# Eight of sixteen token tiles turned by transposing DMA, a reordered first stage, and a halved step 13

## The edit

`xnb` gets four buffers. Tiles 0 to 7 are turned by TensorE as before, in a new order of the first stage: the statistics of four tiles, then their copies, with tiles 2 and 3 turned into the qkv groups' PSUM banks. Tiles 8 to 15 are turned by 64 DMAs that transpose a 128x128 bf16 block each from `xnb` into `xnT`, in SyncE's queue; the blocks of tokens 2 and 3 wait on their semaphores. Weight pieces 0 to 5 follow x tiles 1 to 6. Projection step 13 is done in two parts of 512. The first three groups behind qkv wait for their own bank instead of for all qkv evictions.

```diff
@@ -23,6 +23,7 @@
 SCALE = float(HD) ** -0.5
 NCOMP = 8
 NXT = 7
+NPET = 8
 NRING = 8
 NQKV = 96
 NH = 128
@@ -53,7 +54,7 @@
     return [(h - 107) // 4] if h >= 107 and (h - 107) % 4 == 0 else []
 
 
-LAST_PARTS = [(14, 0, 512), (14, 512, 512), (15, 0, 512), (15, 512, 256), (15, 768, 256)]
+LAST_PARTS = [(13, 0, 512), (13, 512, 512), (14, 0, 512), (14, 512, 512), (15, 0, 512), (15, 512, 256), (15, 768, 256)]
 
 
 def group_order():
@@ -95,17 +96,19 @@
     return 24 + (c - 2) * 12 + comp * 4 + tb
 
 
+TURNED = {(0, 2): (4, 5), (0, 3): (6,), (0, 4): (7,)}
+SCALED = {(0, 1): (4, 5), (0, 2): (6,), (0, 3): (7,), (0, 4): (8,), (0, 5): (9,), (1, 1): (10,), (1, 2): (11,),
+          (1, 4): (12,), (1, 5): (13,), (2, 1): (14,), (2, 2): (15,)}
+
+
 def turned_behind(tb, i):
 
-    return 4 * tb + 4 + i if i < 4 and tb < 3 else None
+    return TURNED.get((tb, i), ())
 
 
 def scaled_ahead(tb, i):
 
-    t = 4 * tb + {1: 6, 2: 7, 4: 8, 5: 9}.get(i, NT)
-    if tb == 0:
-        t = {0: 5, 2: 6, 3: 7, 4: 8, 5: 9}.get(i, NT)
-    return t if t < NT else None
+    return SCALED.get((tb, i), ())
 
 
 def build_program():
@@ -153,7 +156,7 @@
     es_q.close()
     Fg = sb(es_g, "Fg", [128, NC, 2, 1024], BF16)
     xt = sb(es_x, "xt", [128, NXT, CM], F32)
-    xnb = sb(es_x, "xnb", [128, 2, CM], BF16)
+    xnb = sb(es_x, "xnb", [128, 4, CM], BF16)
     es_x.close()
     xre = sb(es_r, "xre", [128, 8, 1024], F32)
     es_r.close()
@@ -175,8 +178,11 @@
 
         return slot("p", 13)[:, 0:n] if at == 768 else slot("p", p)[:, at:at + n]
 
-    def aux_bank(i):
-        return aux[:, (i % 2) * 512:(i % 2) * 512 + 512]
+    def tile_bank(t):
+
+        if t in (2, 3):
+            return qkv_bank(t).bitcast(BF16)
+        return aux[:, (t % 2) * 512:(t % 2) * 512 + 512].bitcast(BF16)
 
     def sem(name):
         return es0.enter_context(nc.semaphore(name))
@@ -195,6 +201,7 @@
     xn_ok = sem("xn_ok")
     tr_pe = sem("tr_pe")
     tr_out = sem("tr_out")
+    turn_in = [sem(f"turn_in{i}") for i in range(4)]
     w_in = [sem(f"w_in{i}") for i in range(NRING)]
     qkv_pe = sem("qkv_pe")
     qkv_out = sem("qkv_out")
@@ -232,7 +239,14 @@
             e.dma_start(out=xt[:, t % NXT, :], in_=x_h[nn, rows, :]).then_inc(x_in[t % NXT], 16)
             if t == 3:
                 e.dma_start(out=bt[:], in_=bt_h).then_inc(bt_in, 16)
-        e.wait_ge(tr_pe, NT)
+            if t == 14:
+                turn_tile(e, NPET)
+        for t in range(NPET + 1, NT):
+            turn_tile(e, t)
+        e.wait_ge(tr_pe, NPET)
+        e.wait_ge(xn_ok, NT)
+        for i in range(4):
+            e.wait_ge(turn_in[i], 256)
         for p in range(8):
             load_rows(e, p)
         e.wait_ge(a_ok, 1)
@@ -250,16 +264,22 @@
                 e.dma_start(out=abuf[hh * 64:hh * 64 + 64, j % 2, :],
                             in_=aw_h[n // 2, n % 2, 2 * c + hh].rearrange("m b -> (m b)").unsqueeze(0).broadcast_to(
                                 (64, 2048))).then_inc(ab_in[j % 2], 16)
-        for p in range(14):
+        for p in range(13):
             store_rows(e, p)
             if p < 8:
                 load_rows(e, p + 8)
         for i, (p, at, n) in enumerate(LAST_PARTS):
-            e.wait_ge(out_ok, 15 + i)
-            e.dma_start(out=out_h[7, :, (p - 14) * 1024 + at:(p - 14) * 1024 + at + n],
-                        in_=outs[:, p - 14, at:at + n]).then_inc(o_done[p - 14], 16)
+            e.wait_ge(out_ok, 14 + i)
+            e.dma_start(out=out_h[p // 2, :, (p % 2) * 1024 + at:(p % 2) * 1024 + at + n],
+                        in_=outs[:, p % 2, at:at + n]).then_inc(o_done[p % 2], 16)
         e.wait_ge(o_done[0], 16 * 9)
-        e.wait_ge(o_done[1], 16 * 10)
+        e.wait_ge(o_done[1], 16 * 11)
+
+    def turn_tile(e, t):
+        e.wait_ge(xn_ok, t + 1)
+        for k in range(KC):
+            e.dma_start(out=xnT[:, k, t * 128:(t + 1) * 128], in_=xnb[:, t % 4, k * 128:(k + 1) * 128],
+                        transpose=True).then_inc(turn_in[t % 4], 16)
 
     def load_rows(e, p):
         e.dma_start(out=xre[:, p % 8, :],
@@ -283,11 +303,11 @@
 
         def tile_transposes(t):
             e.wait_ge(xn_ok, t + 1)
-            if t >= 2:
+            if t >= 4:
                 e.wait_ge(tr_out, t - 1)
-            bank = aux_bank(t).bitcast(BF16)
+            bank = tile_bank(t)
             for k in range(KC):
-                tr = e.transpose(bank[:, k * 128:(k + 1) * 128], xnb[:, t % 2, k * 128:(k + 1) * 128], ident[:])
+                tr = e.transpose(bank[:, k * 128:(k + 1) * 128], xnb[:, t % 4, k * 128:(k + 1) * 128], ident[:])
             tr.then_inc(tr_pe, 1)
 
         def qkv_matmuls(c, comp, tb):
@@ -317,6 +337,7 @@
         def slot_wait(kind, at):
             g = GROUP_AT[kind, at] - 3
             if g < 0:
+                e.wait_ge(qkv_out, NQKV - 6 + 2 * (g + 3) + 2)
                 return
             kind, at = GROUPS[g]
             if kind == "c":
@@ -342,14 +363,15 @@
             return mm
 
         def last_matmuls():
-            i = PIECE_AT["p", NC - 1]
-            weight_wait(i)
             for p, at, n in LAST_PARTS:
+                i = PIECE_AT["p", p // 2]
+                if p == 14 and at == 0:
+                    weight_wait(i)
                 if at == 768:
                     e.wait_ge(gate_ok, 14)
                 elif at == 0:
                     slot_wait("p", p)
-                ps, tok = last_part(p, at, n), (p - 14) * 1024 + at
+                ps, tok = last_part(p, at, n), (p % 2) * 1024 + at
                 for k in range(KC):
                     mm = e.matmul(ps, weight(i)[:, k, :], attnT[:, k, tok:tok + n],
                                   start=(k == 0), stop=(k == KC - 1))
@@ -357,18 +379,21 @@
 
         e.wait_ge(const_ok, 6)
         e.wait_ge(warm_ok, 1)
-        warm_up(18)
+        warm_up(28)
         for t in range(4):
             tile_transposes(t)
-            warm_up(4 if t < 3 else 6)
+            warm_up((5, 5, 1, 3)[t])
         for tb in range(4):
-            e.wait_ge(tr_out, 4 * tb + 4)
+            if tb < 2:
+                e.wait_ge(tr_out, 4 * tb + 4)
+            else:
+                for i in range(4):
+                    e.wait_ge(turn_in[i], 128 * (tb - 1))
             for i in range(6):
                 if tb == 0:
                     weight_wait(i)
                 qkv_matmuls(i // 3, i % 3, tb)
-                t = turned_behind(tb, i)
-                if t is not None:
+                for t in turned_behind(tb, i):
                     tile_transposes(t)
         for c in range(2, NC):
             for comp in range(3):
@@ -379,7 +404,6 @@
                         chunk_scores(0)
                     if (comp, tb) == (1, 2):
                         chunk_scores(c - 1)
-        e.wait_ge(qkv_out, NQKV)
         for h in range(NH):
             half_matmuls("s", h, xnT).then_inc(s_pe, 1)
             if h == 0:
@@ -388,9 +412,9 @@
             for oc in proj_after(h):
                 if oc == 0:
                     e.wait_ge(av_ok, 32)
-                if oc < NC - 1:
-                    half_matmuls("p", 2 * oc, attnT).then_inc(proj_pe, 1)
-                    half_matmuls("p", 2 * oc + 1, attnT).then_inc(proj_pe, 1)
+                for p in (2 * oc, 2 * oc + 1):
+                    if p < 13:
+                        half_matmuls("p", p, attnT).then_inc(proj_pe, 1)
         last_matmuls()
 
     def scalar_program(e):
@@ -400,9 +424,11 @@
 
         def normalize(t):
             e.wait_ge(rs_ok, t + 1)
-            if t >= 2:
-                e.wait_ge(tr_pe, t - 1)
-            e.activation(xnb[:, t % 2, :], xt[:, t % NXT, :], AF.Identity, scale=rstd[:, t:t + 1],
+            if NPET <= t - 4:
+                e.wait_ge(turn_in[t % 4], 128)
+            elif t >= 4:
+                e.wait_ge(tr_pe, t - 3)
+            e.activation(xnb[:, t % 4, :], xt[:, t % NXT, :], AF.Identity, scale=rstd[:, t:t + 1],
                          bias=nmr[:, t:t + 1]).then_inc(xn_ok, 1)
 
         def qkv_evict(c, comp, tb):
@@ -441,17 +467,21 @@
         e.wait_ge(const_ok, 6)
         e.activation(std[:, NT:NT + 1], eps_t[:], AF.Sqrt)
         square_root(0)
-        for t in range(5):
+        square_root(1)
+        for t in range(2):
             normalize(t)
-            square_root(t + 1)
+            square_root(t + 2)
+        normalize(2)
+        normalize(3)
+        square_root(4)
+        square_root(5)
         e.wait_ge(bt_in, 16)
         for tb in range(4):
             for i in range(6):
-                t = scaled_ahead(tb, i)
-                if t is not None:
+                for t in scaled_ahead(tb, i):
                     normalize(t)
-                    if t + 1 < NT:
-                        square_root(t + 1)
+                    if t + 2 < NT:
+                        square_root(t + 2)
                 qkv_evict(i // 3, i % 3, tb)
         for c in range(2, NC):
             for comp in range(3):
```

(40 more changed lines are left out.)

## The computation

```python
def reference(x, Wqkv, bqkv, Wproj, bproj, sel_w, sel_b, comp_w, comp_b):   # x: (4, 4096, 1024) f32
    xn = layernorm(x)                              # over the last axis, eps 1e-5
    # attention over the first axis (n = 4), for each batch position and each of 16 heads of 64
    q, k, v = split(xn @ Wqkv.T + bqkv, 3)
    attn = softmax(mask + 64 ** -0.5 * einsum('bnd,bmd->bnm', q, k))   # mask: prompt mask on (n, m)
    s = einsum('bnm,bmd->bnd', attn, v) @ Wproj.T + bproj              # heads joined again
    # for each output the component whose selector logit is largest, of 8
    logits = (xn @ sel_w.T + sel_b).reshape(4, 4096, 1024, 8)
    comp = einsum('bsi,noi->bsno', xn, comp_w) + comp_b
    g = silu(comp at argmax(logits))
    return x + s * g
```

## Where the time went without the edit

| | |
|---|---|
| time, median of 3 runs | 1155.05 us (1153.68 to 1155.29) |
| profiled execution, its own time | 1154.23 us |
| span of the slowest core (4) | 1152.7 us (all cores 1149.2 to 1152.7) |
| TensorE matmul busy | 1127.5 us, 98% |
| VectorE busy | 641.2 us, 56% |
| ScalarE busy | 269.3 us, 23% |
| share of the chain that ended last | PE 95%, DMA 3%, issue 1%, DVE 1% |
| TensorE's waits for weight pieces in the first stage | 5.9 us, 6 times |

### Profiler output for the unedited kernel

One profiled execution on the slowest core, in us unless ns is written; L12 is line 12 of the kernel. 1 busy time (PEld: TensorE's weight loads), 2 busy tenths in 40 slices (PEclk: granted clock), 3 DMA queues, 4 the chain that ended last, 5 costly groups with the idle time before them and its releaser, 6 DMA issues.

```text
span 1152.7 us, 14439 instructions; the slowest of 8 cores (1149.2 to 1152.7 us)
## 1 busy us (share of the span) xinstructions
PE 1127.5 (98%) x5314; PEld 514.8 (45%) x5420; DVE 641.2 (56%) x603; ACT 269.3 (23%) x293; POOL 86.1 (7%) x171
## 2 busy tenths in 40 slices
PE   6899999999999999999999999999999999999998
PEld 3444444444444444444444444444444444444444
DVE  6632212466646673766467457656673655455556
ACT  4643333311131112112211221122112211111111
POOL 1010000000000000000000000000000000000000
PEclk9999999999999999999999999999999999999999
DMA  9482222243333343333333334333342225443512
GB/s 245 124 199 44 39 38 31 39 80 73 55 74 61 58 74 63 70 60 74 55 55 66 63 57 81 55 74 65 55 74 37 37 37 119 101 81 86 101 45 109
DMA packets 36868, 85.17 MB, mean 74 GB/s; under 512 B 5568, under 2 KB 5952, under 8 KB 36800
## 3 DMA queue, kind: packets, MB, share of 16 engines
q0 software_dynamic: 23040, 41.95, 25.2%
q1 hardware_dynamic: 13760, 42.30, 12.5%
HBM read 117.52 MB, written 8.65 MB: 109 GB/s over the span
## 4 chain that ended last, share of the span: by engine, by line
PE 95%; DMA 3%; issue 1%; DVE 1%; ACT 0%; DVEq 0%; ACTq 0%; SPq 0%; POOLq 0%
PE slot L340 80%; PE slot L298 14%; DMA xt<-x 1%; DMA ring<-w 1%; PE aux L308 1%; PE aux L290 0%; DVE abuf L585 0%; DMA out<-abuf 0%; DVE abuf L571 0%; DVE abuf L589 0%; ACT xnb L405 0%; DVE abuf L575 0%; ACT vA L414 0%; DVE bn L473 0%; DVE bn L474 0%
## 5 line engine op out<-in xcount | busy, mean ns | idle before, releaser
L340 PE MATMUL slot<-xnT,ring 128*128 128x512 bf16 x4013 | 880.8, 379 | 5.4 <-ACT vA L414 1.0
L340 PEld LDWEIGHTS slot<-xnT,ring 128*128 128x128 bf16 x4096 | 400.6, 98 | 484.7 <-issue 1.9
L435 ACT ACTIVATE Cb<-slot,bt 128x1024 bf16<-128x1024 f32 x112 | 124.7, 1113 | 661.8 <-PE slot L340 661.8
L535 DVE SCALAR_TENSOR_TENSOR mask<-slot,bt,Mx 128x1024 uint16<-128x1024 f32 x112 | 143.7, 1283 | 165.7 <-PE slot L340 165.7
L548 DVE COPY_PREDICATED Fg<-mask,Cb 128x1024 bf16<-128x1024 uint16 x112 | 137.4, 1227 | 161.6 <-ACT Cb L435 161.6
L298 PE MATMUL slot<-xnT,ring 128*128 128x512 bf16 x750 | 168.8, 381 | 7.5 <-DMA ring<-w 5.9
L643 POOL DMA_DIRECT2D ring<-w x160 | 84.6, 529 | 1006.5 <-PE slot L340 813.3
L538 DVE SCALAR_TENSOR_TENSOR Mx<-slot,bt,Mx 128x1024 f32<-128x1024 f32 x112 | 143.8, 1284 | 12.8 <-DVE mask L535 1.4
L298 PEld LDWEIGHTS slot<-xnT,ring 128*128 128x128 bf16 x768 | 74.2, 98 | 97.1 <-issue 12.4
L496 DVE TENSOR_TENSOR prod<-qk 128x2048 bf16<-128x2048 bf16 x32 | 37.0, 1220 | 106.6 <-ACT qk L414 101.3
L414 ACT ACTIVATE qk<-slot,bt 128x512 bf16<-128x512 f32 x64 | 43.9, 686 | 69.5 <-PE slot L298 69.5
(11 more groups left out here) (39 smaller groups left out, 136.9 us busy)
## 6 DMA issues: line engine op xcount, KB each, us to landing
ring<-w POOLq DMA_DIRECT2D x160, 256.0 KB, 4.1
abuf<-awgt SPq DMA_DIRECT2D x64, 256.0 KB, 5.0
xt<-x SPq DMA_DIRECT2D x16, 512.0 KB, 11.6
xre<-xf SPq DMA_DIRECT2D x16, 512.0 KB, 7.5
out<-abuf SPq DMA_DIRECT2D x14, 512.0 KB, 3.8
out<-abuf SPq DMA_DIRECT2D x3, 256.0 KB, 2.0
awgt<-Aw SPq DMA_DIRECT2D x8, 32.0 KB, 1.9
out<-abuf SPq DMA_DIRECT2D x2, 128.0 KB, 1.9
```

The lines of the kernel that those rows point to most:

```text
L340: mm = e.matmul(ps[:, q * 512:(q + 1) * 512], weight(i)[:, k, :], rows[:, k, tok:tok + 512], start=(k == 0), stop=(k == KC - 1))
L435: e.activation(dst, slot("c", h)[:], AF.Identity, bias=bt[:, col:col + 1]).then_inc(c_out, 1)
L535: e.scalar_tensor_tensor(out=mask[:, n % 2, :], in0=ps[:], scalar=bt[:, col:col + 1], in1=Mx[:, half, :], op0=ALU.add, op1=ALU.is_gt).then ...
```

## Forecast, written ahead of the run

TensorE, busy without a break from 36 us, was taken to set the end by its queue's start and contents. Gains of 2.5 + 3.6 + 0.7 = 6.8 us, if turned tiles came in time, gave 1148.5 us, range 1143 to 1168.

## On the chip

Run time went up by 5.2%.

The changed kernel takes 1214.86 us (1214.1 to 1215.91), 1.0518 times the time before, with a 95% interval of 1.0506 to 1.053. It is slower by about 60 us. The span of the slowest core, core 5, is 1213.8 us, against 1152.7 us.

What follows compares the result with a forecast made beforehand.

Steps and rivals of the forecast that it cites:

- an ordinary issue: SyncE's queue: a transposing DMA is issued in 0.33 us, 2.6 us a tile, so tile 15 waits only for its own normalization.
- a turning point of 0.47 us for each: 64 transposing DMAs in SyncE's queue: gain and wait cancel near 0.47 us each.
- the strongest way to the other side: SyncE's queue: 0.66 us per transposing DMA, fourth block 13 us late, 1167 us; chance of slower by over 0.2%: 0.38.
- the prediction's own line: Turned tiles' arrival: queue starts about 31.5 us, 64 transposing DMAs run one after the other, then 2 us of landing.
- its other case: SyncE's queue at 0.66 us per transposing DMA: tile 15 is there at about 76 us.
- the start of the fourth: TensorE's fourth block of tokens: starts at 62.52 us before the change and would start near 57.
- The start of the queue: SyncE's transposing DMAs: begin once tile 8 is normalized, about 31.5 us.
- the transposes of tiles 8 to 15: TensorE's chain: eight groups of transposes at 0.45 us each leave it, gaining 3.6 us.
- weight pieces tied to an earlier x tile: Kernel start: piece 5 follows x tile 6 instead of 7, bringing TensorE forward by about 2.5 us.
- the halved projection step: Kernel end: VectorE is behind TensorE; halving step 13 lets it start earlier, an estimated 0.7 us.

## Looking back

### Why the prediction was wrong

**The main cause.** The 64 transposing DMAs go one behind the other through one queue, SyncE's, and each holds it for 1.20 us in the median, whatever it moves; from one to the next it is 1.26 us. Eight tiles of eight blocks take from 41.2 to 122.4 us, and TensorE, whose program can't go round a missing tile, waits 32.0 us ahead of the third block of tokens and 27.7 us ahead of the fourth: 59.7 us, for a time that rose from 1155.05 to 1214.86 us. With tiles 8 to 15 turned by TensorE again and the rest of the change kept, the kernel took 1156.15 us. With one DMA for a whole tile, 8 in place of 64 for the same data, the kernel took 1150.75 us, 0.9973 times the kernel before (0.9963 to 0.9984), and the wait was 1.2 us. With each DMA cut in two the kernel took 1296.13 us. The issue took 1.229, 1.202 and 1.232 us for half a block, a block and eight blocks: a cost per instruction, and none by the amount turned that these three sizes show. Nor was the data path full: the DMA engines' busy share was 0.13 while TensorE stood still. And the first eight transposing DMAs, with none or few ahead of them, already took 1.18 to 1.21 us each.

**The step that failed.** The prediction put a transposing DMA at an ordinary issue, 0.33 us, since no row of the kernel before has one. It measured 1.20 us, 3.7 times that. It saw the right mechanism, a serial queue that the fourth block waits for, and worked out a turning point of 0.47 us for each; but the strongest way to the other side went only to 0.66 us and 1167 us, and the range ended at 1168 us. With no measurement of the term that 64 instructions multiply, an upper bound of twice the cheapest issue had nothing behind it: every 0.1 us more of it is 6.4 us. With the measured 1.26 us from one to the next, the prediction's own line gives tile 15 at 31.5 + 80.6 + 2 = 114 us instead of the 76 us of its other case. It also took the last group of the third block, at 62.52 us, for the start of the fourth, which was at about 64.2 us; that moves the turning point by 0.03 us and decided nothing.

**The start of the queue.** The prediction let the queue start at 31.5 us, when tile 8 would be normalized. It started at 41.2 us, 9.7 us later, which takes the 114 us to the 123.8 us at which the fourth block started. In the new order VectorE's copy of tile 4 stands ahead of the scale factors of tile 6, and TensorE turns tile 4 only behind the third group of matmuls; the copy waited 5.69 us, tile 6 came late, TensorE waited 2.91 us for it, and tile 8 was normalized at 41.14 us where the kernel before had it at 33.1 us. This is read from the timeline; the order of these instructions was not changed by itself. With the turning by DMA put alone into the kernel before, the queue started at 33.56 us, 7.7 us earlier than in the changed kernel, and was done 3.5 us earlier, for its first instructions went through more slowly; that kernel still took 1212.14 us. So the late start is 3 to 8 us of the loss, not its main cause.

**A gain that was right in kind.** The prediction counted the transposes of tiles 8 to 15, 8 x 0.45 = 3.6 us, as time on the path. Once the turned tiles come in time, taking them off TensorE does pay: with one DMA for each tile the kernel took 1150.75 us, against 1156.15 us with these tiles on TensorE and all else the same. These 5.4 us hold more than the transposes: TensorE's waits for tiles 10 and 14, 1.76 us each, are gone too, and a wait of 1.2 us for a turned tile is new. Against the kernel before (1154.1 us) the gain is 3.4 us; that it comes near 3.6 us is a sum of several terms, and the transposes were not measured alone.

**Gains that were not there, or hidden.** 2.5 us were expected from weight pieces tied to an earlier x tile. Piece 5 went out 1.4 us earlier, and TensorE waited 1.4 us less for weights, but 2.9 us for tile 6. With tiles 8 to 15 turned by TensorE again and the rest of the change kept, the kernel took 1156.15 us, 1.0019 times the kernel before (1.0009 to 1.0029): the reordered stage, with its earlier weights, loses a little. And 0.7 us were expected from the halved projection step. With tiles 8 to 15 turned by TensorE, VectorE ended 1.76 us behind TensorE, against 2.40 us before, so about 0.6 us of it was there. In the changed kernel VectorE ended 2.32 us behind: it began step 12 after 1.32 us of waiting for a store instead of the usual 0.77 us for TensorE, and these 0.55 us use the gain up. Why that store landed later stays open.

**A cost that was left out.** The granted clock fell to 0.50 (1.2 GHz) in both waits, and the matmuls behind each started at it: 2.6 us each.

The Trainium skill, "DMA: Bandwidth & Descriptors", section "Rules for kernel authors", says that many small transfers should be made one large one, and that under 64 KB one pays mostly overhead. A block of 128 x 128 bf16 is 32 KB and a tile 256 KB, and the runs here agree: they held the queue for 1.202 and 1.232 us. The bound of 64 KB itself no run here shows.

### What to carry to other kernels

Before work moves from a busy engine to DMA, count the instructions and multiply by what one holds its queue, measured for that kind of DMA; a plain issue is no stand-in for a transposing one. If the cost is by instruction, as here, make each as large as it can be: one transposing DMA for a whole 128 x 1024 tile held the queue for 1.23 us, one for a single block for 1.20 us. And in a stage where each engine runs its program in a fixed order, a copy put ahead of another tile's scale factors can hold that tile up by more than earlier weights give; here the reordered stage as a whole lost 2 us, and the part of that one copy is read from the timeline.

### What the runs showed of the hardware that was not expected

- A transposing DMA from SBUF to SBUF held SyncE's queue for 1.20 to 1.23 us, for 64 x 128, 128 x 128 and 128 x 1024 bf16 alike (medians); a plain load of 128 x 1024 f32 took 0.33 us.
- Eight times the data landed only 0.8 us later: 3.1 against 2.3 us from issue to landing, in the median.
